# A vision tower kernel with new instruction orders, expert casts moved from GpSimd to ScalarE, and stages cut finer

**Profile.** One profiled execution on the slowest core, in us unless ns is written; L12 is line 12 of the kernel. 1 busy time (PEld: TensorE's weight loads), 2 busy tenths in 40 slices (PEclk: granted clock), 3 DMA queues, 4 the chain that ended last, 5 costly groups with the idle time before them and its releaser, 6 DMA issues.

```text
span 498.9 us, 8098 instructions
## 1 busy us (share of the span) xinstructions
PE 420.6 (84%) x3026; PEld 284.6 (57%) x3026; DVE 318.2 (64%) x668; ACT 187.8 (38%) x372; POOL 104.4 (21%) x102
## 2 busy tenths in 40 slices
PE   7969979793658645567988899999999999999995
PEld 5846546462326324334655576676676676676774
DVE  4868789846654571289769758368468467564353
ACT  5557544532233312533224243343343443443321
POOL 1154323200100010050305705116205205200000
PEclk9999899785867876699999999999999999999998
DMA  8800600000000000050014400401203100000001
GB/s 293 332 1 1 252 1 2 0 1 0 0 1 0 2 0 0 4 175 1 2 54 172 175 1 14 163 1 62 112 0 121 52 0 0 1 1 2 1 33 69
DMA packets 7742, 26.24 MB, mean 53 GB/s; under 512 B 2030, under 2 KB 2510, under 8 KB 6558
## 3 DMA queue, kind: packets, MB, share of 16 engines
q1 hardware_dynamic: 7678, 25.82, 13.9%
q0 software_dynamic: 32, 0.00, 0.0%
HBM read 24.50 MB, written 1.32 MB: 52 GB/s over the span
## 4 chain that ended last, share of the span: by engine, by line
PE 58%; DVE 27%; ACT 6%; issue 5%; POOL 2%; DMA 1%; DVEq 0%; SPq 0%; ACTq 0%
PE bank L1207 18%; PE bank L1208 18%; PE bank L1209 18%; DVE front L1009 2%; DVE stats L818 2%; DVE front_weights L1033 2%; DVE front L1137 2%; DVE front L810 2%; DVE wl L810 1%; ACT Y L723 1%; DVE front L1139 1%; POOL rstd L575 1%; ACT front_weights L689 1%; PE bank L1495 1%; DVE front L1132 1%
## 5 line engine op out<-in xcount | busy, mean ns | idle before, releaser
L1009 DVE SCALAR_TENSOR_TENSOR front<-bank,front 128x384 f32<-128x384 f32 (+1 forms) x96 | 53.3, 555 | 92.5 <-PE bank L1209 81.3
L689 ACT ACTIVATE front_weights<-front 128x384 f16<-128x384 f32 (+1 forms) x96 | 50.3, 524 | 113.9 <-DVE front L1009 113.9
L1207 PE MATMUL bank<-front,wh 128*128 128x386 f16 (+1 forms) x256 | 84.7, 331 | 9.9 <-ACT front L679 6.2
L1207 PE MATMUL bank<-wh,front_weights 128*128 128x256 f16 x288 | 80.2, 278 | 13.6 <-DVE front_weights L1033 12.3
L1208 PE MATMUL bank<-front,wh 128*128 128x386 f16 (+1 forms) x256 | 84.7, 331 | 0.0
L1209 PE MATMUL bank<-front,wl 128*128 128x386 f16 (+1 forms) x256 | 84.3, 329 | 0.0
L1208 PE MATMUL bank<-wl,front_weights 128*128 128x256 f16 x288 | 80.0, 278 | 0.0
L1209 PE MATMUL bank<-wh,front_weights 128*128 128x256 f16 x288 | 80.0, 278 | 0.0
L1033 DVE TENSOR_TENSOR front_weights<-front,front_weights 128x384 f16<-128x384 f32 (+1 forms) x96 | 64.3, 669 | 23.5 <-ACT front_weights L689 22.8
L679 ACT ACTIVATE front<-bank 128x384 f32<-128x384 f32 (+1 forms) x96 | 46.0, 479 | 74.8 <-PE bank L1209 74.5
L610 POOL TENSOR_TENSOR odd_chunk<-y2T,front 128x384 f32<-128x384 f32 (+1 forms) x42 | 49.1, 1202 | 109.2 <-DMA front<-raw_rows_sp 40.4
(11 more groups left out here) (205 smaller groups left out, 702.6 us busy)
## 6 DMA issues: line engine op xcount, KB each, us to landing
wst<-w SPq DMA_DIRECT2D x8, 1024.0 KB, 4.8
wst<-w SPq DMA_DIRECT2D x8, 512.0 KB, 6.4
front<-score_rows SPq DMA_DIRECT2D x6, 576.0 KB, 6.3
front<-xT SPq DMA_DIRECT2D x4, 576.0 KB, 8.5
wst<-wqkv SPq DMA_DIRECT2D x1, 1536.0 KB, 14.1
front<-xT SPq DMA_DIRECT2D x3, 384.0 KB, 5.2
out_patch<-front SPq DMA_DIRECT2D x3, 384.0 KB, 2.4
wst<-tok_w SPq DMA_DIRECT2D x3, 256.0 KB, 4.5
```

The source lines that it names most:

```text
L689: A.activation(Hh[:, (par + c) % 2, m, 0:w], Tt[:, m % 2, 0:w], ACT.Copy).then_inc(h_hi, 1)
L1009: V.scalar_tensor_tensor(out=Tt[:, m % 2, 0:w], in0=hidden_bank(static, e, i, 1)[:, 0:w], scalar=ST_ / (SXS * SW), in1=sg[:, m % 2, 0:w], ...
L1207: mm(out, ah, bh, start=start and i == 0, stop=False, skip_group_check=free)
```

**Starting point.**

| | before |
|---|---|
| median of 3 runs | 500.2 us |
| profiled execution, its own time | 500.72 us |
| its span | 498.9 us |
| PE busy | 420.6 us (84%) |
| DVE busy | 318.2 us (64%) |
| ACT busy | 187.8 us (38%) |
| POOL busy | 104.4 us (21%) |
| mean granted clock of PE | 0.929 |

**Computes.**

```python
# token layer
tok = einsum('bnd,de->bne', patchify(x), W) + b          # 768 -> 256
h = layernorm(concat([cls, tok]) + pos) * gamma + beta
h = concat([cls_tok, h])
# attention-like layer: a scan over the tokens, gated by a softmax over 8 heads
y = layernorm(h)
q, k, v = y @ Wq + bq, y @ Wk + bk, y @ Wv + bv          # 256 -> 512
attn = softmax(einsum('bhd,bhd->bh', q_t, k_t) * scale)  # for every token
state = decay * state + (1 - decay) * attn[..., None] * v_t
out = (q * states + sigmoid(q * aug)) @ Wo + bo          # 512 -> 256
h = h + layernorm(out) * ln_scale + ln_bias
# experts: every expert takes its 1024 best tokens of 1216
y = layernorm(h)
scores = softmax(y @ wg)                                 # 8 experts
top_scores, sel = top_k(scores.T, 1024)
for e in range(8):
    t = y[sel[e]] * top_scores[e]
    h[sel[e]] += (silu(t @ w1[e]) * (t @ w3[e])) @ w2[e] # 256 -> 512 -> 256
```

**Change tried.** The four lists are written anew. GpSimd's two weight casts (I0, I1; 3,072 columns each) go; ScalarE makes them in two halves each (I00, I01, I10, I11; 1,536 columns each), so `ew_hi` counts two more. The second piece of the patch product of chunk 2 (F21) goes slot by slot on PE (F210, F211, F212). The down product of expert 0 for chunks 0 and 1 goes tile by tile (D00, D01, D02, D10, D11, D12), the special tokens' part with the last tile. In the hidden layer of expert 0, silu (ACT H) and the high half (ACT h) become stages apart, as do the gated product (DVE H) and the low half (DVE h); for the later experts the calls are the same as before.

```diff
-        PE_ORDER = """F20 F21 T00 T01 Q00 Q01 S00 Q02 S01 T10 Q03 S02 T11 S03 q10 k10 A0 v10 V00 q11 k11 V01 v11 S10 q12 k12 V02
-                   v12 S11 T20 O00 q13 k13 V03 v13 O01 S12 T21 S13 O02 O03 A1 q20 k20 V10 v20 q21 k21 v21 S20 q22 k22 V11
-                   v22 G00 S21 G01 q23 k23 V12 O10 M0 v23 S22 O11 S23 V13 X00 O12 X01 O13 H00 H01 A2 V20 H02 H03 V21 G10 D0
-                   O20 G11 M1 V22 O21 V23 X10 O22 X11 H10 O23 H11 H12 H13 D1 G20 G21 M2 X20 X21""".split()
-        ACT_ORDER = """F2 W1 U0 U1 U2 B0 T00 T01 U3 E0 q00 v00 q01 v01 q02 B1 v02 T10 q03 v03 T11 L0 q10 A0 v10 B2 q11 v11 P00
-                    q12 P01 v12 T20 q13 P02 v13 T21 P03 L1 A1 q20 v20 q21 v21 q22 N0 P10 v22 G00 G01 q23 P11 v23 K0 X0 P12
-                    X00 X01 P13 L2 H00 A2 H01 N1 H02 P20 H03 G10 G11 P21 K1 X1 P22 X10 X11 P23 H10 H11 H12 N2 H13 G20 G21
-                    K2 X2 X20 X21""".split()
-        DVE_ORDER = """F10 A0 F11 B0 F20 C0 F21 W0 W1 U1 T00 T01 U2 A1 Q00 B1 C1 Q01 A2 B2 Q02 T10 C2 E0 Q03 T11 U3 L0 Q10
-                    R00 Q11 R01 P00 Q12 T20 R02 P01 Q13 R03 P02 T21 P03 L1 J00 O0 N0 Q20 J01 Z0 Q21 R10 J02 P10 Q22 J03 R11
-                    P11 Q23 G0 R12 J04 P12 X00 X01 R13 J05 P13 L2 O1 H00 N1 H01 Z1 H02 R20 H03 P20 R21 P21 G1 R22 P22
-                    X10 X11 R23 P23 H10 J10 H11 J11 J12 O2 N2 H12 J13 Z2 J14 H13 J15 G2 X20 X21""".split()
-        POOL_ORDER = "A0 C0 T0 A1 C1 A2 T1 C2 T2 I0 O0 I1 Z0 O1 Z1 O2 Z2".split()
+        PE_ORDER = """F20 T00 T01 F210 Q00 F211 Q01 F212 S00 Q02 S01 T10 Q03 S02 T11 S03 q10 A0 k10 V00 v10 q11 k11 V01 v11
+                   S10 q12 k12 O00 V02 v12 S11 T20 q13 k13 O01 V03 v13 S12 T21 O02 S13 O03 A1 q20 k20 V10 v20 q21 k21 v21
+                   S20 q22 k22 V11 v22 S21 q23 G00 k23 G01 V12 M0 v23 O10 S22 O11 S23 V13 X00 O12 X01 H00 H01 O13 A2 H02
+                   V20 H03 D00 V21 D01 G10 D02 G11 O20 V22 M1 X10 V23 X11 O21 H10 O22 H11 O23 H12 H13 G20 D10 G21 D11 M2
+                   D12 X20 X21""".split()
+        ACT_ORDER = """F2 W1 U0 U1 U2 B0 T00 T01 q00 v00 U3 q01 v01 E0 B1 q02 v02 T10 q03 v03 T11 L0 q10 A0 v10 B2 q11 P00
+                    v11 q12 P01 v12 T20 q13 I00 P02 v13 T21 I01 P03 L1 A1 q20 v20 q21 v21 q22 N0 P10 G00 G01 q23 v22 P11 K0
+                    v23 X0 P12 X00 L2 X01 H00 h00 P13 H01 A2 h01 H02 h02 H03 h03 N1 G10 P20 G11 P21 K1 X1 X10 X11 P22 H10
+                    h10 P23 H11 h11 H12 h12 H13 h13 I10 I11 N2 G20 G21 K2 X2 X20 X21""".split()
+        DVE_ORDER = """F10 A0 F11 B0 F20 C0 A1 W1 F21 W0 T00 T01 U1 U2 Q00 B1 C1 Q01 A2 E0 B2 Q02 C2 T10 Q03 T11 U3 L0 Q10
+                    R00 Q11 P00 R01 Q12 P01 R02 T20 Q13 P02 R03 T21 P03 L1 O0 N0 Q20 Z0 Q21 R10 Q22 P10 R11 J00 Q23 P11 G0
+                    R12 J01 P12 X00 L2 X01 J02 J03 R13 H00 P13 h00 H01 J04 h01 O1 H02 N1 h02 Z1 H03 J05 h03 R20 R21 P20 G1
+                    P21 R22 X10 X11 P22 R23 H10 P23 h10 H11 O2 h11 N2 H12 h12 Z2 H13 J10 h13 J11 J12 G2 J13 X20 J14 X21
+                    J15""".split()
+        POOL_ORDER = "A0 C0 A1 T0 C1 A2 T1 C2 T2 O0 Z0 O1 Z1 O2 Z2".split()
...
-                elif stage[0] == "I":
-                    weights_hi(c, c)
...
+                elif stage[0] == "I":
+                    act.wait_ge(ew_in[c], 32)
+                    half = slice(m * EK * HID * 3 // 2, (m + 1) * EK * HID * 3 // 2)
+                    A.activation(wh[:, c, half], wst[:, c, half], ACT.Copy, scale=SW).then_inc(ew_hi, 1)
...
-                    hidden(0, 0, c, m)
+                    gate_silu(0, 0, c, m)
+                elif stage[0] == "h":
+                    hidden_hi(0, 0, c, m)
...
-                            dve.wait_ge(ew_hi, e + 2)
+                            dve.wait_ge(ew_hi, e + 4)
...
-                    dve.wait_ge(ew_hi, c + 1)
+                    dve.wait_ge(ew_hi, 2 * c + 1 + m // 3)
...
-                    hidden(0, 0, c, int(stage[2]))
+                    gated(0, 0, c, m)
+                elif stage[0] == "h":
+                    hidden_lo(0, 0, c, m)
...
-            def down(e, par, c):
+            def down(e, par, c, tiles=range(TPC)):
...
-                for i in range(TPC):
+                for i in tiles:
...
+                if TPC - 1 not in tiles:
+                    return
...
-            def tok_piece(c, i):
+            def tok_piece(c, i, slots=None):
...
-                    tok_piece(c, m)
+                    tok_piece(c, m, sl if len(stage) == 3 else sl[int(stage[3]):][:1])
...
-                    down(0, 0, c)
+                    down(0, 0, c, (m,))
```

More of the change, by code:

```diff
@@ L670, in tokens_hi, with gate_silu @@
                 A.activation(xh[par][c][:, k, :], X32[:, k, a:a + w], ACT.Copy, scale=SXS).then_inc(xs_hi, 1)
-            def hidden(e, par, c, m):
+            def gate_silu(e, par, c, m):
                 static = isinstance(e, int)
-                w, j = width(c), e * NCH + c
-                n, i = j * HK + m, c * HK + m
+                w, n, i = width(c), (e * NCH + c) * HK + m, c * HK + m
                 act.wait_ge(g_mm, n + 1)
@@ L680, in hidden, with hidden_hi @@
                              scale=1.0 / (SXS * SW)).then_inc(silu_ready, 1)
+            def hidden_hi(e, par, c, m):
+                static = isinstance(e, int)
+                w, j = width(c), e * NCH + c
+                n = j * HK + m
+                act.wait_ge(t_ready, n + 1)
+                if not static or j >= 2:
+                    act.wait_ge(dn_mm, j - 1)
+                A.activation(Hh[:, (par + c) % 2, m, 0:w], Tt[:, m % 2, 0:w], ACT.Copy).then_inc(h_hi, 1)
+            def hidden(e, par, c, m):
+                static = isinstance(e, int)
+                n, i = (e * NCH + c) * HK + m, c * HK + m
+                gate_silu(e, par, c, m)
                 for ahead, piece in token_pieces(static, e, i):
@@ L685, in hidden @@
                     tokens_hi(1 - par if ahead else par, piece)
[L686 to L689, removed]
+                hidden_hi(e, par, c, m)
                 if static and n == 19:
@@ L999, in search_round, with gated @@
                 steps.did(V.tensor_tensor(lo[:], lo[:], inc[:], ALU.bitwise_or))
-            def hidden(e, par, c, m):
+            def gated(e, par, c, m):
                 static = isinstance(e, int)
-                w, j = width(c), e * NCH + c
-                n, i = j * HK + m, c * HK + m
+                w, n, i = width(c), (e * NCH + c) * HK + m, c * HK + m
                 dve.wait_ge(u_mm, n + 1)
@@ L1011, in hidden, with hidden_lo @@
                                        op1=ALU.mult).then_inc(t_ready, 1)
+            def hidden_lo(e, par, c, m):
+                w, n = width(c), (e * NCH + c) * HK + m
+                dve.wait_ge(h_hi, n + 1)
+                V.tensor_tensor(Hl[:, (par + c) % 2, m, 0:w], Tt[:, m % 2, 0:w],
+                                Hh[:, (par + c) % 2, m, 0:w], ALU.subtract).then_inc(h_lo, 1)
+            def hidden(e, par, c, m):
+                static = isinstance(e, int)
+                n, i = (e * NCH + c) * HK + m, c * HK + m
+                gated(e, par, c, m)
                 if static:
@@ L1031, in hidden @@
                         weights_lo(1 - par, i - 6)
-                dve.wait_ge(h_hi, n + 1)
-                V.tensor_tensor(Hl[:, (par + c) % 2, m, 0:w], Tt[:, m % 2, 0:w],
-                                Hh[:, (par + c) % 2, m, 0:w], ALU.subtract).then_inc(h_lo, 1)
+                hidden_lo(e, par, c, m)
                 if static:
@@ L1368, in tok_piece @@
                 pe.wait_ge(px_lo, px_pieces_until(c - 1) + i + 1)
-                for s in slots_of(c):
+                slots = slots_of(c) if slots is None else slots
+                for s in slots:
                     if s:
```

**Predicted.** The first 208 us were taken as bound by a DVE-ACT-PE chain in list order, the expert part by PE, unchanged. Terms 3.3 + 3 + 2.5 - 2 = 6.8 us took 500.2 to about 493.5 us, range 487 to 499.5.

**After the run.** Change in run time: -5.9%.

The changed kernel took 471.31 us (median of 4 runs, 468.03 to 472.47); the kernel before, run beside it on the same chip, 499.92 us. The ratio is 0.9414 with a 95% interval of 0.935 to 0.9478. That is 28.6 us by the medians, where 6.7 were forecast.

A forecast was written before the change was run, and what follows sets the result against it.

The forecast's parts named there:

- GpSimd's casts gone: In the first 208 us, a scan loses 1.4 us and a low half about 1.9 us to the casts; together 3.3 us.
- the down product of chunk 0 cut: It held PE's queue 8.8 us, then its own work blocked later chunks; cutting it puts 3 us off the chain.
- that of chunk 1 cut: Between last low half and transposes it took 6.8 us; tiles fill waits for y2T casts and gate softmax, gaining 2.5 us.
- the casts on ScalarE ahead of the last norm: The last two of four casts, at most 2.1 us each, push the final norm back by about 2 us.
- the chain in the lists: In the first 208 us, time is set by DVE to ACT to PE and back, each in its list's order.
- Its account of the other side: Finer order holds engines at new places, casts delay scan halves and norm, down tiles precede gate product: about 503 us; slower 0.11.

**Why the prediction was wrong: the direction held, the order was left out of the sum.**

**What it was.** The prediction said 493.5 us in a range from 487 to 499.5, as three gains and one cost: GpSimd's casts gone (3.3 us), the down product of chunk 0 cut (3), that of chunk 1 cut (2.5), the casts on ScalarE ahead of the last norm (-2). The kernel took 471.31 us against 499.92 us, ratio 0.9414 (0.935 to 0.9478).

**The main cause.** Most of the gain is the order of the stages in the four lists, in the stretch from the output norm of chunk 0 to the expert part. With the finer stages of expert 0 and the casts taken back and the new order kept, the kernel took 477.37 us, ratio 0.9522: 22.7 of the 28.6 us. In the traces of the kernels before and after that middle stretch fell from 123.1 to 95.9 us while VectorE's work in it hardly changed (67.8 and 66.6 us). In the kernel before, engines stood at the head of their lists before something slow, with ready work behind it that another engine needed. The clearest case is the last norm in ScalarE's list: ScalarE sat idle for 6.2 us until GpSimd had the factors, with a silu behind it for which VectorE waited 3.7 us and, through it, TensorE 8.8 us. Moving the two norms of chunks 1 and 2 behind the silus in ScalarE's list of the kernel before, and nothing else, gave 494.27 us (ratio 0.988, 0.9836 to 0.9924). Moving the gate product of chunk 0 and its exponential ahead of other work as well gave 490.38 us (ratio 0.9791). So four stages in other places are worth 10.3 us, more than the whole forecast.

**The step that failed.** The prediction said that the gain is what leaves the chain in the lists, then priced only the operations that the change names, the casts and the cut down products, and gave the new places of the other stages nothing. Their places were in the diff, and the waits were in the trace. That is 22.7 us missing from the sum. Its account of the other side put the new places on the cost side alone.

**What it read wrongly.** It took the 8.8 us that TensorE waited for a low half as a wait at the down product of chunk 0. It was at that of chunk 1 (183.5 to 192.2 us): the row of waits gives no time. At chunk 0 TensorE waited 3.0 us. The cause was not the size of the down product either, but the norm ahead of the silu. With the two norms moved the wait fell to 5.59 us with the product still whole.

**What it had right in size.** Its own terms make 6.8 us; the measured counterpart, the finer stages and the casts together, is 6.1 us (477.37 to 471.31). That the sums are this close is in part luck, for the terms came out unevenly. With the down products alone whole again the kernel took 475.72 us, so they are worth 4.4 us against 5.5 forecast. For chunk 1 that came as told: the tiles fill the gaps of the gate, and from the last norm's statistics to the candidate search of the expert part the kernel after takes 20.2 us against 22.8 with whole products, 2.6 us for a term of 2.5. For chunk 0 the term of 3 us failed: from the output norm of chunk 0 to the fourth scan of chunk 2 both traces take 66.3 us. What the prediction saw there in the kernel before was real: the whole product and an output product behind it left ScalarE idle for 8.1 us ahead of the second gate transpose of chunk 1. But once the order was new, cutting the product gave nothing more. With the casts alone back on GpSimd it took 474.44 us, 3.1 us more against 1.3 forecast; the intervals overlap, so this size is not settled. On ScalarE the last norm was pushed back as said: its factors were there at 163.67 us, and it began at 165.62 us, behind the two casts of 2.8 us in all. Of these 1.95 us only 1.0 reached the search, since with the casts on GpSimd the stretch from that norm's statistics to the search took 19.2 us against 20.2. With each high and low half of the hidden layer again directly behind its silu or product the kernel took 472.82 us, which can't be told from the kernel after. By the medians the single effects add to 9.0 us where all together cost 6.1; the intervals are too wide to say whether they overlap.

**What stays open.** Set against the 22.7 us of the new order, four moves in the old one give 10.3. Three of the four stand in the new lists as well; in the fourth the new list has the gate product of chunk 0 ahead of the output product but still behind the matmul that spreads a head's softmax over its columns. Two further moves, the down product of chunk 0 with an output product to behind the gate product of chunk 1 and the low halves of weights to behind the last hidden tile, gave 488.45 us, 12.7 us less than the kernel before beside it and so 2.4 us more than the four, with overlapping intervals. Against the four moves the trace has 4.4 us saved at the third scan of chunk 2 and only 0.8 left at the fourth, with a wait of 5.0 us between them where there had been 2.9. Of these two the new lists have only the later place of the low halves; their first output product of chunk 2 and all of chunk 0's down product stay ahead of that gate product. So some 10 us belong to other places, or to places that fit one another in all four lists, and no run here names them singly. That they are also waits at the head of a list is likely, since the work is nearly the same and the time is not, but it is argued, not shown.

**What to carry to other kernels.**

When engines work off fixed lists and none is full, look in each list for a stage that waits long for a slow round trip (a norm's factors, a gate) and ask what stands ready behind it and who needs that; moving it behind the ready work gave 6.4 us here for two stages. In a diff that rewrites orders, price the moves by the waits with their times and places, before the operations that the change is named for. A single move can give a wait on to the next stage, as 4.4 us saved became 0.8 us one scan later. So the lists have to be changed together and the trace looked at again.

**What the runs showed of the hardware.**

A cast on GpSimd did not merely slow VectorE beside it. In the kernel with the casts put back, a scan that takes 1.03 us alone began 1.0 us into a cast and ended 0.86 us behind the cast's end, in 2.91 us: about as if it had stood still until the cast was over. The Trainium skill, in "SBUF — State Buffer", section "Who interferes with whom", says that a VectorE instruction with two SBUF inputs contends with a GpSimd instruction that reads SBUF, and that the later one blocks fully. The trace agrees: the scan with both inputs in SBUF took 2.91 us, and four sums with two such inputs took 3.50 us, 1.66 otherwise. An operation beside the first of the two casts with one input from a bank of PSUM took its usual 0.55 us:

```profile
64.25 0.55 DVE L1158 TENSOR_TENSOR front<-bank,front 128x384 f32<-128x384 f32 x1
```

The granted clock of TensorE in the middle stretch was 0.75 with the gaps of before, 0.79 with the new order alone and 0.81 after. So the stretch with smaller gaps also ran at a somewhat higher mean clock, a mixture of the levels of 1.2 and 2.4 GHz; TensorE's busy time there was 77.0, 75.9 and 72.7 us. The four moved stages gained nothing by the clock: it was 0.75 both before and with them, and the stretch was 123.1 and 112.9 us long. With the new order alone TensorE's busy time fell by 1.1 us of the 22 us that the stretch became shorter. How much of the rest of the gain the clock gave is not separated by any run.
